# Last combination, norm and projections of a four-layer decoder in one program, batch by batch

**Profiler page.** How to read it: one execution, slowest core, us unless ns; L and a number is a source line. 1 busy time by engine, 2 the same in 40 slices (tenths; PEclk the granted TensorE clock), 3 DMA queues, 4 the chain that set the end, 5 groups by cost and what they waited for, 6 DMA issues and landing times. The chain is left out here.

```text
span 2741.2 us, 39673 instructions
## 1 busy us (share of the span) xinstructions
PE 2203.6 (80%) x13714; PEld 1653.0 (60%) x13714; DVE 1758.4 (64%) x3821; ACT 1180.0 (43%) x1669; POOL 564.7 (21%) x542
## 2 busy tenths in 40 slices
PE   5898729994999689999999998999609919529992
PEld 4433419993533368888888873332509908429992
DVE  4697448875799357778786765773527646626663
ACT  3476416651277434454454442665205403224440
POOL 4111233325211120000000001000352263151114
PEclk8899859996899789999999996999859959759996
DMA  4432027733422025545454533220016231052313
GB/s 142 151 100 73 16 70 247 235 126 104 141 72 71 8 73 161 171 133 176 147 163 150 173 118 84 60 60 16 6 64 223 84 77 56 17 186 100 101 52 102
DMA packets 187711, 295.20 MB, mean 108 GB/s; under 512 B 25040, under 2 KB 105449, under 8 KB 187552
## 3 DMA queue, kind: packets, MB, share of 16 engines
q1 hardware_dynamic: 179872, 274.65, 32.1%
q0 software_dynamic: 7680, 18.52, 2.3%
HBM read 238.28 MB, written 55.31 MB: 107 GB/s over the span
## 5 line engine op out<-in xcount | busy, mean ns | idle before, releaser
L830 ACT ACTIVATE att_probs<-att_ST 128x1024 f32<-128x1024 f32 x384 | 378.3, 1023 | 202.9 <-PE att_ST L691 100.3
L791 DVE TENSOR_REDUCE att_M<-att_SA 128x1 f32<-128x512 f32 x512 | 318.7, 683 | 78.0 <-PE att_SA L676 75.7
L676 PE MATMUL att_SA<-att_Ks,att_Qs 48*128 48x512 f32 x768 | 286.4, 520 | 28.3 <-DMA att_Qs<-qparts 15.4
L676 PEld LDWEIGHTS att_SA<-att_Ks,att_Qs 48*128 48x128 f32 x768 | 117.0, 195 | 198.7 <-DVE att_M L791 110.2
L81 PE MATMUL experts_Y<-matrices_W_high,experts_hT_high 128*128 128x256 f32 x768 | 226.8, 295 | 1.8 <-DVE experts_hT_low L76 1.8
L691 PE MATMUL att_ST<-att_Qs,att_Ks 50*128 50x512 f32 x768 | 187.7, 465 | 37.0 <-DMA att_Qs<-att_mT 22.3
L83 PE MATMUL experts_Y<-matrices_W_high,experts_hT_low 128*128 128x256 f32 x768 | 215.3, 280 | 0.0
L82 PE MATMUL experts_Y<-matrices_W_low,experts_hT_high 128*128 128x256 f32 x768 | 215.3, 280 | 0.0
L728 PE MATMUL att_O<-att_probs,att_Vg 128*32 128x512 f32 x1536 | 212.0, 625 | 1.6 <-ACT att_probs L830 1.6
L76 POOL TENSOR_TENSOR matrices_W_low<-matrices_raw,matrices_W_high 128x2048 fp32r<-128x2048 f32 x29 | 133.8, 4614 | 365.9 <-ACT matrices_W_high L1784 365.9
L1840 DVE CAST experts_hT_high<-experts_h 128x320 fp32r<-128x320 f32 (+1 forms) x320 | 175.4, 555 | 51.3 <-ACT experts_h L1794 50.0
(11 more groups left out here) (422 smaller groups left out, 5734.7 us busy)
## 6 DMA issues: line engine op xcount, KB each, us to landing
gated_raw<-in_w_gated SPq DMA_DIRECT2D x136, 384.0 KB, 4.2
matrices_raw<-in_L_ffn_w SPq DMA_DIRECT2D x32, 1024.0 KB, 6.3
gated_comb<-comb SPq DMA_DIRECT2D x128, 256.0 KB, 3.6
matrices_raw<-in_L_ffn_W SPq DMA_DIRECT2D x16, 1024.0 KB, 6.8
att_Ks<-kparts SPq DMA_DIRECT2D x96, 128.0 KB, 2.8
att_Qs<-qparts SPq DMA_DIRECT2D x96, 128.0 KB, 3.2
qparts<-att_probs SPq DMA_DIRECT2D x36, 256.0 KB
kparts<-att_probs SPq DMA_DIRECT2D x32, 256.0 KB
```

The costliest lines, as they stand in the source:

```text
L676: nc.tensor.matmul(SA[:, slot, :], Qs[rows, g, j2, qt * P:(qt + 1) * P], Ks[rows, g, j2, :], start=True, stop=True).then_inc(sa_ready, 1)
L791: ins = nc.vector.tensor_reduce(M[:, G % 2, c:c + 1], SA[:, at % RING, :], AX.X, ALU.max)
L830: nc.scalar.activation(probs[:, kt % 2, j2], ST[:, j2], ACT.Exp).then_inc(exp_done, 1)
```

**Old kernel.**

- time, median of 3 runs: 2743.39 us (2740.88 to 2745.59)
- profiled execution, time: 2742.79 us
- profiled execution, span: 2741.2 us
- granted TensorE clock, mean: 0.882
- PE busy: 2203.6 us (80%)
- DVE busy: 1758.4 us (64%)
- ACT busy: 1180.0 us (43%)
- POOL busy: 564.7 us (21%)

**Task.**

```python
# end of _L2_ffn_ref: each token takes its two rows of y, weighted
y_tok = y.reshape(E * B * cap, C)[flat_idx.reshape(-1)].reshape(B, T * K, C)
y_tok = y_tok * (p_flat * keep.astype(x.dtype))[:, :, None]
x = x + y_tok.reshape(B, T, K, C).sum(axis=2)
# _L3_xattn_ref on q_in = layernorm(x), k_in = v_in = ctx_1024, d = 256
Q = q_in @ Wq.T + bq
K = k_in @ Wk.T + bk
V = v_in @ Wv.T + bv
att = jnp.einsum('bsd,btd->bst', Q, K) * d ** -0.5
att = att + beta_risk * phi_risk + beta_prio * phi_prio - beta_impl * phi_impl
x = x + jnp.einsum('bst,btd->bsd', jax.nn.softmax(att, axis=-1), V)
```

**Modification.** The combination of the third layer, the norm of the last layer and its projections become one program. Keys and values of the context are placed in TensorE's order ahead of each batch's turns and queries (9, 4 and 3 of the 16 items ahead of batches 0, 1 and 2); a value item covers two tiles. As each batch's eight gathers are added, its statistics are taken, GpSimd computes the reciprocal deviation between two gathers, ScalarE normalises, and the turned rows and queries follow. ScalarE takes the high parts and the values straight from PSUM, and VectorE the low parts, with the bias in the same operation; GpSimd takes no low parts there. The scale of the queries goes into Wq and its bias. The weights' loads are issued at the start of this program, and four loads of phi behind them. The clear of the semaphores stands ahead of the combination and no longer behind it.

```diff
-def whole_attention(nc, k, io):
+def whole_attention(nc, k, io, moe, r):
...
         with ExitStack() as inner:
-            w = Weights(Phase(nc, inner, "whole_w"))
-            w.W = {n: w.pair(n, [P, KD, D], io["L3_xattn_" + n].rearrange("(c p) o -> p c o", p=P)) for n in ("Wq", "Wk", "Wv")}
-            w.bias = {n: w.array(n, [P, KD], io["L3_xattn_" + n]) for n in ("bq", "bk")}
-            normalised(nc, k, inner, "ln_whole", w)
-            whole_project_phase(nc, k, io, w)
+            k.xnT = Pair.of(Phase(nc, inner, "whole_kept"), "xnT", [P, KD, N])
+            combine_project_phase(nc, k, io, moe, r)
         whole_attend_phase(nc, k, io)
...
-def whole_project_phase(nc, k, io, w):
...
+def combine_project_phase(nc, k, io, moe, r):
...
+    T2 = 2 * P
+    PER = TPB * moe.picks
+    todo = [(t, p) for t in range(NT) for p in range(moe.picks)]
+    before = k.n_gathered
+    k.n_gathered += len(todo) // GATHERS
+    KV = [i for b in range(B) for m in range(KD) for i in (("value", b, m), ("key", b, m))]
+    split = (0, 9, 13, len(KV), len(KV))
+    order = []
+    for b in range(B):
+        order += KV[split[b]:split[b + 1]] + [("turn", b, 0), ("turn", b, 1), ("query", b, 0), ("query", b, 1)]
+    at = {item: n for n, item in enumerate(order)}
+    BANKS = 6
     with ExitStack() as ctx:
+        ph = Phase(nc, ctx, "combine_whole")
+        g = ph.sb("g", [P, GATHERS, D])
+        xn = ph.sb("xn", [P, 2, TPB, D])
+        mean, diff, var, rstd = (ph.sb(n, [P, NT]) for n in ("mean", "diff", "var", "rstd"))
+        raw = {n: ph.sb(n + "_raw", [P, KD, D]) for n in ("Wv", "Wk", "Wq")}
+        W = {n: Pair.of(ph, n, [P, KD, D]) for n in ("Wv", "Wk", "Wq")}
+        bias = {n: ph.sb(n, [P, KD]) for n in ("bq", "bk")}
+        q_bias = ph.sb("q_bias", [P, KD])
+        A = ph.ps("A", [P, BANKS, S])
+        added = ph.sem("added")
...
+        scale = {"Wv": 1.0, "Wk": 1.0, "Wq": D ** -0.5}
+        def bank(item):
+            return at[item] % BANKS
+        def freed(eng, item):
+            eng.wait_ge(bank_free[bank(item)], at[item] // BANKS + 1)
+        def turned(item):
+            return A[:, bank(item), :].rearrange("p (c t) -> p c t", c=KD)
+        def high_number(item):
+            return len([i for i in order[:at[item]] if i[0] != "value"]) + 1
+        def target(item):
+            what, b, i = item
+            if what == "turn":
+                return k.xnT[:, :, b * S + i * T2:b * S + (i + 1) * T2]
+            return (k.qT if what == "query" else k.kT)[:, i, b * S:(b + 1) * S]
         with nc.Block() as block:
             @block.sync
             def _(sp):
+                for i, n in enumerate(W):
+                    sp.dma_start(raw[n][:], io["L3_xattn_" + n].rearrange("(c p) o -> p c o", p=P)).then_inc(w_loaded[i], 16)
+                for n in bias:
+                    sp.dma_start(bias[n][:], io["L3_xattn_" + n]).then_inc(b_loaded, 16)
                 for t in range(PHIS):
                     load_phi(sp, k, io, t)
+            @block.gpsimd
+            def _(pool):
+                def deviation(b):
+                    tiles = slice(b * TPB, (b + 1) * TPB)
+                    pool.wait_ge(var_ready, b + 1)
+                    nc.gpsimd.tensor_tensor(rstd[:, tiles], var[:, tiles], k.half[:, tiles], ALU.pow).then_inc(rstd_ready, 1)
+                for i, (t, p) in enumerate(todo):
+                    if i >= GATHERS:
+                        pool.wait_ge(added, i - GATHERS + 1)
+                    pool.indirect_dma_start(out=g[:, i % GATHERS, :], out_offset=None, in_=k.yg[0:moe.slots, :],
+                                            in_offset=bass.IndirectOffsetOnAxis(ap=r.take[:, p, t:t + 1], axis=0),
+                                            bounds_check=moe.slots - 1, oob_is_err=False
+                                            ).then_inc(k.gathered[i % GATHERS], 16)
+                    if i >= PER and i % PER == 2:
+                        deviation(i // PER - 1)
+                deviation(B - 1)
             @block.tensor
             def _(pe):
+                def turn(item):
+                    _, b, h = item
+                    pe.wait_ge(xn_ready, 2 * b + h + 1)
+                    for i in range(2):
+                        for c in range(KD):
+                            mm = nc.tensor.transpose(turned(item)[:, c, i * P:(i + 1) * P], xn[:, b % 2, 2 * h + i, c * P:(c + 1) * P],
+                                                     k.identf[:])
+                    mm.then_inc(item_ready, 1)
+                def values(item):
+                    _, b, m = item
+                    pe.wait_ge(w_split, 1)
+                    for half in range(2):
+                        tok = b * S + (2 * m + half) * P
+                        for kd in range(KD):
+                            mm = product(nc, A[:, bank(item), half * D:(half + 1) * D], k.ctxT[:, kd, tok:tok + P],
+                                         W["Wv"][:, kd, :], kd == 0, kd == KD - 1)
+                    mm.then_inc(item_ready, 1)
+                def project(item):
+                    what, b, m = item
+                    if what == "key":
+                        pe.wait_ge(w_split, 2)
+                    else:
+                        pe.wait_ge(w_split, 3)
+                        for h in range(2):
+                            freed(pe, ("turn", b, h))
+                    mat, src = (W["Wk"], k.ctxT) if what == "key" else (W["Wq"], k.xnT)
                     for kd in range(KD):
+                        mm = product(nc, A[:, bank(item), :], mat[:, kd, m * P:(m + 1) * P], src[:, kd, b * S:(b + 1) * S],
                                      kd == 0, kd == KD - 1)
+                    mm.then_inc(item_ready, 1)
+                for n, item in enumerate(order):
+                    if n >= BANKS:
+                        pe.wait_ge(bank_free[n % BANKS], n // BANKS)
+                    if item[0] == "turn":
+                        turn(item)
+                    elif item[0] == "value":
+                        values(item)
+                    else:
+                        project(item)
+            @block.scalar
+            def _(act):
+                def normalise(b, h):
+                    if b >= 2:
+                        act.wait_ge(item_ready, at[("turn", b - 2, h)] + 1)
+                    for t in range(b * TPB + 2 * h, b * TPB + 2 * h + 2):
+                        ins = nc.scalar.activation(xn[:, b % 2, t % TPB, :], k.x[:, t, :], ACT.Identity, scale=rstd[:, t:t + 1],
+                                                   bias=diff[:, t:t + 1])
+                    ins.then_inc(xn_ready, 1)
+                for i, n in enumerate(W):
+                    act.wait_ge(w_loaded[i], 16)
+                    nc.scalar.activation(W[n].high[:], raw[n][:], ACT.Copy, scale=scale[n]).then_inc(w_high, 1)
+                act.wait_ge(b_loaded, 32)
+                nc.scalar.activation(q_bias[:], bias["bq"][:], ACT.Copy, scale=scale["Wq"]).then_inc(bias_scaled, 1)
+                act.wait_ge(bias_scaled, 1)
+                for n, item in enumerate(order):
+                    what, b, m = item
+                    if what == "turn" and m == 0:
+                        act.wait_ge(mean_ready, b + 1)
+                        for h in range(2):
+                            normalise(b, h)
+                    act.wait_ge(item_ready, n + 1)
+                    if what == "value":
+                        t = b * TPB + 2 * m
+                        nc.scalar.copy(k.V[:, t:t + 2, :], A[:, bank(item), :].rearrange("p (t d) -> p t d", t=2)
+                                       ).then_inc(bank_free[bank(item)], 1)
+                    elif what == "turn":
+                        nc.scalar.copy(target(item).high, turned(item)).then_inc(item_high, 1)
+                    else:
+                        nc.scalar.activation(target(item).high, A[:, bank(item), :], ACT.Identity,
+                                             bias=(bias["bk"] if what == "key" else q_bias)[:, m:m + 1]).then_inc(item_high, 1)
             @block.vector
             def _(dve):
+                v = nc.vector
+                def low(item):
+                    what, b, m = item
+                    dve.wait_ge(item_high, high_number(item))
+                    if what == "turn":
+                        ins = low_part(v, target(item), turned(item))
+                    else:
+                        to = target(item)
+                        ins = v.scalar_tensor_tensor(out=to.low, in0=A[:, bank(item), :],
+                                                     scalar=(bias["bk"] if what == "key" else q_bias)[:, m:m + 1],
+                                                     in1=to.high.bitcast(F32), op0=ALU.add, op1=ALU.subtract)
+                    ins.then_inc(bank_free[bank(item)], 1)
+                step = Steps(dve, dve_step)
+                def add(i):
+                    t, p = todo[i]
```

(92 more changed lines are left out.)

**Predicted.** Nothing wide was taken as the limit: three programs stand one behind the other. 99 us before becomes 61 for the gather stage plus 16 behind it, 77, so 22 us gained: 2721 us, range 2706 to 2735.

**Outcome.** The edit saved 0.76% of the run time.

The kernel takes 2725.44 us (median of 4 runs, 2722.3 to 2725.75) against 2743.83 us before: a ratio of 0.9924 with a 95% interval of 0.9907 to 0.9942, 18.4 us less.

What follows compares the result with a forecast made beforehand.

Steps and rivals of the forecast that it cites:

- The mechanism of the gain: Keys, values and the norm, turns and queries of batches 0 to 2 run beside the gathers; 22 us gained.
- the growth of the gather stage: Combination of the third layer, first add to last row statistics: grows from 43 to about 61 us.
- What stays behind the last add: Batch 3's statistics, power, scaled tiles, turns, queries and halves remain after the gathers, together about 16 us.
- Statistics, the power and two scaled tiles: Batch 3, behind the last add: statistics 1.5 us, the power 1.7 us, two scaled tiles 1.
- The last two queries: Batch 3, behind the last add: two queries at half clock, 2.6 us each.
- The late start: Start of the gather stage: the first adds wait for the three weight splits, 3 us.
- key items at the low clock: Gather stage: VectorE stands in program order behind the first key items, which begin at the low clock, 5 us.
- three powers between gathers: Gather stage, GpSimd: each of three powers sits between gathers and waits for VectorE's statistics, 2.5 us each.
- the low parts of products and turns: Gather stage: twenty 0.7 us halves share VectorE with the adds and lengthen the ring's turn, 3 us.
- The attention behind the change: After the projections: may trim the gain by one or two us, since TensorE reaches it less busy than before.
- The rival: Gather stage and tail: adds tied to products never leaving the low clock, 107 us against 99, near 2751 us; slower 0.03.

**Why the prediction came out as it did.**

The prediction was 2721 us, 22 us gained, and the kernel took 2725.44 us, 18.4 us less than before. The mechanism of the gain was right, and the sum came near. But the growth of the gather stage, one part of that sum, was put down to a cause that the runs did not bear out.

**The cause.** The gain is the overlap: context keys and values, and the norm and queries of three batches, run on TensorE, ScalarE and VectorE while GpSimd gathers. With the gathers taken out in front and the same new program run behind them, the kernel took 2761.68 us, 36.2 us more than with the overlap, and more than the original 2743.83. With the gathers in front and the new program run stage by stage it took 2747.13 us, no different from the original, so the new split of work is not the gain either. With only keys and values moved behind the gathers it took 2739.3 us. In the traces the stretch from the experts' end to the first attention operation went from 109.0 to 85.5 us, 23.5 us; without keys and values in it the overlap brings 6.8 of that, and they add 16.7.

**What stays behind the last add.** Predicted about 16 us, from terms that add up to 14.9; the trace shows 15.8, where 55.8 stood before. So the closeness is in part luck. Statistics, the power and two scaled tiles were priced at 4.2 us, and TensorE's first turn began 5.9 us in, because ScalarE, in its order, first had to evict batch 2's second query, whose matmuls ended only 4.0 us in. The last two queries took 4.9 us where 5.2 were priced, most of their matmuls 0.63 us long, as at the lower clock, and the last three 0.40 to 0.42; over the last 7.7 us the granted clock was 0.66.

**The late start.** Predicted 3 us of waiting for the weights to be split before the first add. From the first gather to the first add it is 6.1 us where 2.9 us were, so the 3 us came. Another 1.1 us passed ahead of the first gather (4.8 us behind the experts' end, 3.7 before), in a kernel whose semaphore clear now stands there.

**The growth of the gather stage, the step that failed.** The prediction let it grow from 43 to about 61 us with the late start in it: 3 us for the start, 5 for key items at the low clock, 7.5 for three powers between gathers, 3 for the low parts of products and turns (the transposed rows) sharing VectorE with the adds. Its terms add up to 61.5. The measured total is near (55.5 us, and 4.3 us more ahead of the first add, 59.8 together), but the shares are wrong. The first batch, where the key items were priced at 5 us, lost about 2 (13.2 us against 11.4), since TensorE reached a granted clock of 0.97 there. The three powers, the largest term, did take GpSimd 2.0 to 2.6 us each with the wait for the statistics, but they held up the adds visibly once, by 3.1 us in batch 1. Batches 2 and 3, for which little but the powers and the shared halves was charged, took 14.8 and 14.5 us against 10.6 and 10.9. With 28 of the 32 gathers left out the stage still took 51.6 us, and with a ring of eight slots 56.1 us: the gathers are 3.9 us of its growth of 12.1, and the ring none. What sets the rest is the order of a batch's compute: TensorE waits for normalised rows (1.8 us ahead of a turn) and then for the turns' low parts (1.5 to 1.9 us ahead of a query), the queries start at the lower clock, and VectorE, in its own order, stands at the low parts of queries and turns (up to 1.5 and 2.3 us), which wait for ScalarE's high parts, before it may add the next gather. With the combination run ahead and no gather in the program, successive batches follow each other on VectorE after 15.9 and 15.0 us; in the changed kernel, with the gathers, after 15.6 and 14.9. That this chain sets the pace is read from the waits and from this agreement; no run shortened the chain itself. The "power between gathers" was mostly a cost of an engine that had stopped being the limit.

**The part of the gain that was not foreseen to be missing.** The stretch gave 23.5 us and the traces' ends differ by 17.8. The other 5.5 us lie ahead of the change, where the experts of the third layer end at 2197.4 us instead of 2191.9. At the norm of the first mixture, far ahead of the change, the two traces already lie 5.4 us apart (347.1 and 352.5), and a second trace of the unchanged kernel has 352.7 there. Eight traces with the same code up to the experts' end lie between 2191.9 and 2197.5. So this can be spread from run to run. A systematic part is not excluded: the timed runs give 18.4 us as well, with an interval of 15.9 to 25.5 us that holds both 18.4 and 23.5. The attention behind the change was foreseen to lose one or two microseconds and lost none that shows: from its first operation to the end of the span it is 440.3 us before and 440.5 after.

**The rival.** The slower ending, at 2751 us, asked for products that never leave the low clock. The granted clock was 0.97, 0.55, 0.85 and 0.74 in the four batches, so it did not happen; batch 1 came near that level, and still took 13.1 us and not 22. The same batch order without the overlap, though, did end above the original kernel, at 2761.68 us.

**A choice that brings nothing by itself.** The change takes the high and low parts straight from PSUM (the memory that TensorE writes to) on ScalarE and VectorE, which removes 16 operations of 1.3 us from GpSimd. A subtraction of 128x512 takes 1.31 us on GpSimd and 0.69 us on VectorE, a ratio of 1.9. The Trainium skill's "Trainium Architecture — The Big Picture", under "The five engines, in one table", calls GpSimd twice as slow as VectorE in streaming elementwise work; the traces agree. Yet the new split, run stage by stage without overlap, gave a ratio of 1.0005 (0.9989 to 1.0022) to the kernel before: GpSimd's low parts had followed each other every 1.45 us, and in the new split TensorE's items follow every 1.36 to 1.40. A tile of 128x256 took 0.59 us to normalise on ScalarE where it had taken 0.44 on VectorE, now on the path of every batch. What the split should bring is a GpSimd free for gathers; no run put the low parts back on it beside them.

**What to carry to other kernels.**

Look for work that depends on nothing in a latency-bound stage (here two thirds of the projections, on the context alone) and put it beside that stage first: added to the batches it brought more than twice what they brought alone (16.7 us against 6.8). A batch-by-batch order has a price of its own, here 14.6 us where nothing hides it (2761.68 against 2747.13 us stage by stage): TensorE waits at every hand-over, and its granted clock is 0.67 to 0.79 where the stage-by-stage projections have 0.98. When a stage is filled like this, ask which resource is the limit afterwards, and price delays only on that one.

**What was not expected of the hardware.**

An indirect gather of 128 rows of 1 KB took GpSimd 1.02 to 1.04 us in the mean (1.00 to 1.23) plus 0.30 us before the next, with four slots or eight, with idle neighbours or busy ones: 32 gathers are 42 us of GpSimd whatever the ring. The power on 128x4 took 1.17 us in the mean and on 128x8 1.67 us, so halving the elements saved 30%. TensorE's granted clock was 0.97 over the first batch (0.91 with the gathers left out) although it had been busy for only 2.6 of the 10.9 us ahead of it, all of them at the end and at 0.50. The low clock that the prediction feared for the key items reached only the first two matmuls of the first one (0.63 and 0.48 us); the next ones took 0.40.
